# Attention with group norm: V's low parts ahead of the next image's moments on the vector engine

## The diff under test

In V's stage of images 1 to 15, DVE's order changes: V's fifth and sixth low parts now stand directly behind the fourth, P's sixth low part behind them, then V's last two; the four moments of the next image follow, and then P's last two low parts. ScalarE's and TensorE's orders and all semaphores' counts stay as they are.

```diff
@@ def body(b, has_next): on DVE
                 split_v(b, 2)
                 transpose_blocks(b, 7)
                 split_v(b, 3)
+                split_v(b, 4)
+                split_v(b, 5)
+                split_pt(b, 5)
+                split_v(b, 6)
+                split_v(b, 7)
                 if has_next:
-                    moments(b + 1, 0)
-                split_pt(b, 5)
-                split_v(b, 4)
-                if has_next:
-                    moments(b + 1, 1)
-                split_v(b, 5)
+                    for k in range(KC):
+                        moments(b + 1, k)
                 split_pt(b, 6)
-                if has_next:
-                    moments(b + 1, 2)
-                split_v(b, 6)
-                if has_next:
-                    moments(b + 1, 3)
-                split_v(b, 7)
                 split_pt(b, 7)
                 if has_next:
                     group_stats(b + 1)
```

## What the kernel has to compute

```python
# x: (16, 512, 32, 32) f32; weights (512, 512)
xn = group_norm(x, 32 groups) * gamma + beta
q, k, v = conv1x1(xn, wq, bq), conv1x1(xn, wk, bk), conv1x1(xn, wv, bv)   # each (B, C, H*W)
energy = jnp.einsum('bci,bcj->bij', q, k) * C ** (-0.5)
attn = jax.nn.softmax(energy, axis=-1)
out = jnp.einsum('bij,bcj->bci', attn, v).reshape(B, C, H, W)
return conv1x1(out, wp, bp) + x
```

## The kernel as it stood

| | |
|---|---|
| time, median of 3 runs | 2060.16 us (2059.72 to 2060.34) |
| the profiled execution's own time | 2060.21 us |
| its span | 2058.4 us |
| TensorE busy | 2048.4 us (100% of the span) |
| weight loads (PEld) | 1675.7 us (81%) |
| DVE busy | 1552.7 us (75%) |
| ScalarE busy | 759.3 us (37%) |
| granted TensorE clock | 1.0 |

### Profiler output for the unedited kernel

One profiled execution on the slowest core, in us unless ns is written; L12 is line 12 of the kernel. 1 busy time (PEld: TensorE's weight loads), 2 busy tenths in 40 slices (PEclk: granted clock), 3 DMA queues, 4 the chain that ended last, 5 costly groups with the idle time before them and its releaser, 6 DMA issues.

```text
span 2058.4 us, 26573 instructions
## 1 busy us (share of the span) xinstructions
PE 2048.4 (100%) x8930; PEld 1675.7 (81%) x8930; DVE 1552.7 (75%) x2736; ACT 759.3 (37%) x1133; POOL 20.3 (1%) x41
## 2 busy tenths in 40 slices
PE   9999999999999999999999999999999999999999
PEld 5888888888888888888888888888888888888887
DVE  8686877968778687786868878687796877868772
ACT  2233434334342443424334243342433434244340
POOL 0000000000000000000000000000000000000000
PEclk9999999999999999999999999999999999999999
DMA  3431533325243352433515324153332524325143
GB/s 124 144 121 66 175 108 111 113 85 175 87 124 100 104 167 75 144 102 103 156 66 163 119 85 142 61 173 112 102 122 74 182 91 121 103 94 176 36 134 113
DMA packets 173384, 239.46 MB, mean 116 GB/s; under 512 B 15664, under 2 KB 146736, under 8 KB 173360
## 3 DMA queue, kind: packets, MB, share of 16 engines
q1 hardware_dynamic: 171968, 236.00, 36.5%
q10 hardware_dynamic: 1392, 3.15, 0.4%
HBM read 138.42 MB, written 100.66 MB: 116 GB/s over the span
## 4 chain that ended last, share of the span: by engine, by line
PE 64%; DVE 15%; DMA 12%; SPq 5%; issue 3%; ACT 0%; DVEq 0%; ACTq 0%
PE ps L372 21%; PE ps L374 21%; PE ps L373 21%; DMA scratch<-blocks_out 11%; DVE blocks_out L938 6%; SPq L279 5%; DVE bn L760 2%; DVE tv_lo L949 2%; DVE up_lo L944 2%; DVE prob L931 1%; DVE ps L913 1%; DMA w_pt<-wp_t 1%; PE ps L558 1%; DVE max_part L903 0%; ACT tv_hi L639 0%
## 5 line engine op out<-in xcount | busy, mean ns | idle before, releaser
L372 PE MATMUL ps<-up_hi,tv_hi 128*128 128x512 f32 x1024 | 400.0, 391 | 3.3 <-DVE tv_lo L949 3.1
L373 PE MATMUL ps<-up_lo,tv_hi 128*128 128x512 f32 x1024 | 398.5, 389 | 0.0
L374 PE MATMUL ps<-up_hi,tv_lo 128*128 128x512 f32 x1024 | 398.5, 389 | 0.0
L938 DVE STREAM_TRANSPOSE blocks_out<-prob 128x1024 f32<-128x1024 f32 x128 | 159.4, 1245 | 99.7 <-DMA scratch<-blocks_out 94.5
L372 PEld LDWEIGHTS ps<-up_hi,tv_hi 128*128 128x128 f32 x1024 | 192.2, 188 | 48.6 <-DVE tv_lo L949 9.2
L374 PEld LDWEIGHTS ps<-up_hi,tv_lo 128*128 128x128 f32 x1024 | 192.2, 188 | 40.3
L373 PEld LDWEIGHTS ps<-up_lo,tv_hi 128*128 128x128 f32 x1024 | 192.2, 188 | 39.5
L635 ACT ACTIVATE up_hi<-blocks_in 128x1024 fp32r<-128x1024 f32 x128 | 135.6, 1059 | 222.7 <-DMA blocks_in<-scratch 222.7
L372 PE MATMUL ps<-m_hi,x_hi 128*128 128x512 f32 x512 | 201.0, 393 | 1.2 <-ACT prob L625 0.9
L372 PE MATMUL ps<-x_hi,g_hi 128*128 128x512 f32 x512 | 199.6, 390 | 0.0
L374 PE MATMUL ps<-m_hi,x_lo 128*128 128x512 f32 x512 | 199.4, 389 | 0.0
(11 more groups left out here) (112 smaller groups left out, 3091.6 us busy)
## 6 DMA issues: line engine op xcount, KB each, us to landing
scratch<-blocks_out SPq DMA_DIRECT2D x512, 128.0 KB, 2.9
blocks_in<-scratch SPq DMA_DIRECT2D x128, 512.0 KB, 3.3
x_in<-x SPq DMA_DIRECT2D x62, 512.0 KB, 5.4
res<-x SPq DMA_DIRECT2D x64, 256.0 KB, 3.7
blocks_in<-x SPq DMA_DIRECT2D x64, 256.0 KB, 3.7
out<-res SPq DMA_DIRECT2D x64, 256.0 KB, 2.6
out<-blocks_in SPq DMA_DIRECT2D x64, 256.0 KB, 2.5
w_k<-wk ACTq DMA_DIRECT2D x4, 256.0 KB, 4.8
```

The source lines that it names most:

```text
L372: nc.tensor.matmul(acc, left_hi, right_hi, start=start, stop=False, skip_group_check=adds)
L373: nc.tensor.matmul(acc, left_hi, right_lo, start=False, stop=False, skip_group_check=adds)
L374: return nc.tensor.matmul(acc, left_lo, right_hi, start=False, stop=stop, skip_group_check=adds)
L938: nc.vector.transpose(blocks_out[:].rearrange("p (q t a) -> p t q a", q=NQ, t=NT), prob[:, n % 2, :].rearrange("p (t q a) -> p t q a", q=N ...
```

## Timing with the edit

About level: a run takes 0.36% less time than it did.

The changed kernel takes 2053.01 us (median, 2051.39 to 2054.03) where the kernel before takes 2059.94 us in the same comparison: 6.93 us less, ratio 0.9964 with a 95% interval of 0.9952 to 0.9977. The profiled execution took 2054.03 us, its span is 2052.2 us, and the granted clock is 1.0 in both.

The account below looks back on a forecast made before the run. The prediction took TensorE as the limit where the change acts, its matmuls following every 0.227 us. Removing 14 losses of 0.49 us, about 7.0 us, with later work mostly absorbed, gave 2053.2 us, range 2051.0 to 2056.0.

Parts of the forecast that it names:

- The cause: Output stage: TensorE waits for V's seventh low part, made behind next image's moments, 14 times; the stall goes.
- The size: TensorE's matmuls in the output stage: 0.49 us lost in the image shown, 14 such losses about 7.0 us.
- The lead: V's seventh low part on DVE: there near 1005.1 us, over 1.5 us before TensorE asks for it.
- The pause ahead of the sixth low part: V's stage: DVE stands idle about 2.5 us, as ScalarE's three last high parts start only at 1002.18 us.
- What is given back: DVE after V's low parts: moments, two P low parts, statistics and first result some 2 us later, mostly absorbed.
- The other side: Late statistics push next image's low parts past their products, up to 1 us per image; near 2067 us; slower 0.04.

## Looking back

### Why the prediction was right, and where its steps were off

- **The cause.** The main cause of the 6.93 us is one wait: TensorE stood still once in each of 14 loop images for the low part of V's seventh tile, which DVE made behind the next image's moments. In the image near 1005 us of the trace before, that low part began at 1006.59 us (the prediction calls this the time when it came), was there near 1007.27 us, and TensorE's step began at 1007.32 us. With DVE's order as before, and only TensorE's step that reads that part put six places later, the kernel took 2051.92 us against 2060.76 us; the 9.2 us that the weight loads had waited for V's low parts were gone in that kernel as in the changed one.
- **The size.** The prediction took the lost matmul time of one image, 0.49 us, for all 14, about 7.0 us, and not the 9.2 us that the weight loads waited. The starts of the matmuls in all 14 images give 7.2 us, 0.37 to 0.73 us in an image. The distance between matmul starts was the right measure: a weight load that normally runs under the matmul before it counts as idle for longer than the matmuls stand still.
- **The close match is partly luck.** The measured 6.93 us have a 95% interval from 4.7 to 9.9 us. In the traces, TensorE needs 8.5 us less from the first output product of image 1 to that of image 15 (246.78 to 2010.99 us before, 249.14 to 2004.84 us after), most of it the 7.2 us of stalls, but the profiled execution of the changed kernel reached image 1's 2.4 us later. The reorder does not cause that delay: with the same reorder and the moments doubled the mark is 246.78 us again, and with DVE's order untouched and the step put off it is 248.15 us. What causes it is open.
- **The whole gain comes from little.** The prediction priced the reorder as a whole. One moment of 1.2 us moved behind the seventh low part gave it all: 2052.60 us. The rest of the reorder only widened the lead, from 0.5 to 1.1 us in that kernel to 1.3 to 1.8 us.
- **The lead came as forecast.** Over 1.5 us was forecast for the seventh low part. The trace after has 1.54 to 1.82 us in 13 of the 14 loop images and 1.3 us in the one near 1005 us, where ScalarE began its last three high parts of V only 0.24 us ahead of the first output product, and 0.50 to 0.77 us ahead in the others. The pause ahead of the sixth low part, about 2.5 us by the forecast, took 2.65 us in that image.
- **What is given back.** The forecast was that statistics and first result come some 2 us later and that idle time absorbs most of it. Counted from the first output product of their image, the last step of the statistics began 10.6 us behind it before and 12.6 us after, in the mean of the 14 images, and the first result 11.1 and 12.7 us behind it: 2.0 and 1.7 us later. In the image near 1005 us the statistics are 2.9 us later (10.06 and 12.97 us), the most of all 14. No loss is seen in the time, so all of it was absorbed as far as can be measured, not only most: DVE's waits for TensorE ahead of the second half's results fell from 49.7 to 32.8 us, and its waits for ScalarE ahead of the next image's low parts from 28.5 to 10.8 us, 34.6 us together, while the waits for V's high parts rose by 36.5 us (11.4 to 47.9). DVE's idle time moved from the later stages into V's stage. With the moments doubled behind V's last low part, 4.7 us an image later still, the kernel took 2052.84 us, as the changed kernel does.
- **The other side.** The slower outcome, near 2067 us by late statistics, was ruled out by the same kernel with the moments doubled. The position of the work is what costs: one more moment of 1.2 us ahead of the seventh low part made it 2076.79 us, 16.0 us more than before, or 1.14 us for each of 14 images; the same kind of work, four times as much, behind the eighth low part cost nothing that can be measured.

The Trainium skill, page "Perfetto Trace Analysis", section "Identifying the Most-Contended Engine", holds that matmul busy time says little of how far TensorE is from its limit. This case's trace agrees: TensorE shows 100% before and after, 2048.4 and 2044.8 us, while 7.2 us of standing still, read from the starts of the matmuls, went away.

### What to carry to other kernels

Where one engine is nearly full, look for its few waits and take their price from the distance between its instructions' starts. Then order the feeding engine's work by deadline: what the full engine takes next goes first, what is wanted later behind it. Once the part comes in time nothing more is gained, so one small piece of work moved, or the consuming step put off, does as much as a full reorder.

### What the hardware showed that was not expected

A stalled step costs a little more than its wait. In the kernel before, TensorE's timeline of the seventh step, its first two matmuls, reads:

```profile
1007.32 0.50 PE L372 MATMUL ps<-up_hi,tv_hi 128*128 128x512 f32 x1 [0.22 <-DVE tv_lo L949]
1007.65 0.39 PE L373 MATMUL ps<-up_lo,tv_hi 128*128 128x512 f32 x1
```

The weight loads around the seventh low part in the same kernel:

```profile
1006.49 0.19 PEld L374 LDWEIGHTS ps<-up_hi,tv_lo 128*128 128x128 f32 x1
1007.32 0.19 PEld L372 LDWEIGHTS ps<-up_hi,tv_hi 128*128 128x128 f32 x1 [0.64 <-DVE tv_lo L949]
```

The load of the stalled step starts with its matmul, at 1007.32 us, while the load of the step before started at 1006.49 us for a matmul at 1006.71 us, 0.22 us ahead. The stalled matmul starts 0.38 us late (0.61 us behind the one before it instead of 0.227 us) and shows 0.50 us instead of 0.39 us, and the next one starts 0.33 us later instead of 0.227 us, so about 0.1 us is added to the wait. In each of the 14 images it was 0.11 us; why this much is not shown. The Trainium skill, page "TensorE: Matmul & The Clock Gate", section "Architectural detail: the array is 16× 32×32, not 1× 128×128", says that TensorE's queue can pull a weight load ahead of running matmuls. The unstalled loads here agree, being 0.22 us early.
